# Moving the front normalisation to a body's first 17 units, reordering routes and tile list in the last body, and multiplying constants ahead of the first projections

**Trace summary.** One profiled execution on the slowest core, in us unless ns is written; L12 is line 12 of the kernel. 1 busy time (PEld: TensorE's weight loads), 2 busy tenths in 40 slices (PEclk: granted clock), 3 DMA queues, 4 the chain that ended last, 5 costly groups with the idle time before them and its releaser, 6 DMA issues.

```text
span 596.5 us, 11622 instructions
## 1 busy us (share of the span) xinstructions
PE 511.0 (86%) x3510; PEld 277.6 (47%) x3510; DVE 435.0 (73%) x1207; ACT 285.1 (48%) x536; POOL 328.8 (55%) x533
## 2 busy tenths in 40 slices
PE   0636989799989998999899989999999997897892
PEld 0323445345644554455445544554455452475671
DVE  3487777868886898789878987897778779256230
ACT  0030565447554755575456646653665455422220
POOL 4600388438646864686467656624672524437773
PEclk9986999899989999999999999997999899799896
DMA  5024423203321333133313231322132246546880
GB/s 137 16 87 129 163 79 84 60 2 82 81 80 62 81 83 98 49 82 82 99 43 86 83 104 34 89 74 93 32 90 73 96 72 127 166 139 221 286 283 14
DMA packets 47978, 57.32 MB, mean 96 GB/s; under 512 B 8737, under 2 KB 38848, under 8 KB 47784
## 3 DMA queue, kind: packets, MB, share of 16 engines
q1 hardware_dynamic: 40366, 41.09, 25.7%
q0 software_dynamic: 5968, 14.05, 6.5%
q10 hardware_dynamic: 1584, 1.44, 0.8%
HBM read 18.78 MB, written 15.94 MB: 58 GB/s over the span
## 4 chain that ended last, share of the span: by engine, by line
PE 52%; DVE 26%; issue 9%; ACT 4%; DMA 3%; POOL 2%; SPq 2%; POOLq 0%; ACTq 0%; DVEq 0%
PE ps L1080 11%; DVE negm L727 9%; PE ps L1174 8%; PE ps L1155 8%; PE ps L1137 7%; PE ps L1088 6%; PE ps L1420 3%; ACT probs L567 3%; PE ps L1140 2%; PE ps L1071 2%; PE ps L1117 2%; DVE xr L698 2%; DVE nv L688 2%; SPq L297 2%; DVE qk L720 2%
## 5 line engine op out<-in xcount | busy, mean ns | idle before, releaser
L727 DVE TENSOR_REDUCE negm<-ps 128x1 f32<-128x384 f32 (+3 forms) x352 | 218.2, 637 | 67.2 <-PE ps L1140 58.8
L567 ACT ACTIVATE probs<-ps 128x512 f32<-128x512 f32 (+1 forms) x352 | 189.5, 559 | 135.2 <-PE ps L1155 109.7
L441 POOL TENSOR_SCALAR_AFFINE_SELECT probs<-probs 128x128 f32<-128x128 f32 (+2 forms) x352 | 121.0, 352 | 199.5 <-ACT probs L567 191.2
L1137 PE MATMUL ps<-ks,qs 96*128 96x384 bf16 (+3 forms) x512 | 134.9, 309 | 8.6 <-DVE negm L727 8.5
L1155 PE MATMUL ps<-qs,ks 99*128 99x256 bf16 (+3 forms) x512 | 131.2, 308 | 7.3 <-ACT probs L567 7.2
L1174 PE MATMUL ps<-probs,vbuf 128*32 128x512 f32 (+3 forms) x1024 | 100.2, 465 | 2.1 <-POOL probs L441 2.1
L1155 PEld LDWEIGHTS ps<-qs,ks 99*128 99x128 bf16 x512 | 46.4, 99 | 79.6 <-ACT probs L567 36.1
L1140 PE MATMUL ps<-causal,idb 128*128 128x128 bf16 x384 | 83.2, 224 | 0.0
L1080 PE MATMUL ps<-xnT,wqk 128*128 128x512 f32 x128 | 71.0, 644 | 3.0 <-DVE qk L720 2.3
L1137 PEld LDWEIGHTS ps<-ks,qs 96*128 96x128 bf16 x512 | 48.3, 99 | 37.1 <-DVE negm L727 22.3
L521 ACT ACTIVATE xnT<-ps 128x256 f32<-128x256 f32 (+1 forms) x55 | 24.3, 447 | 74.6 <-PE ps L1407 46.6
(11 more groups left out here) (112 smaller groups left out, 590.0 us busy)
## 6 DMA issues: line engine op xcount, KB each, us to landing
qs<-parts SPq DMA_DIRECT2D x186, 64.0 KB
ks<-parts SPq DMA_DIRECT2D x176, 64.0 KB
qs<-routed_rows SPq DMA_DIRECT2D x20, 258.0 KB, 3.7
ks<-routed_rows SPq DMA_DIRECT2D x19, 258.0 KB, 3.6
routed_rows<-pad SPq DMA_DIRECT2D x9, 258.0 KB, 6.7
we<-in_w_exp SPq DMA_DIRECT2D x1, 2048.0 KB, 8.6
ks<-parts ACTq DMA_DIRECT2D x16, 64.0 KB
wqk<-in_w_qk SPq DMA_DIRECT2D x1, 512.0 KB, 3.7
```

Source lines behind the costliest of these rows:

```text
L441: nc.gpsimd.affine_select(out=v, in_=v, compare_op=ALU.is_ge, fill=zero, base=0, pattern=[[0, U2[k][2]], [1, P]], channel_multiplier=-1).t ...
L567: nc.scalar.activation(probs[:, n % RING, 0:w], ps[:, S2B + n % 2, 0:w], ACT.Exp, scale=HEAD_DIM ** -0.5).then_inc(exped.sem, 1)
L727: nc.vector.tensor_reduce(negm[:, g % 2, h0:h0 + n, i], ps[:, S1B + at % 3, 0:n * (i + 1) * P].rearrange("p (h w) -> p h w", h=n), AX.X, A ...
L1137: mm = pe.matmul(ps[:, bank, x_ * w:(x_ + 1) * w], q[0:TROWS, hd, i * P:(i + 1) * P], kk[0:TROWS, hd, 0:w], start=i > 0, stop=i == 0 and x ...
```

**Starting point.**

| what | value |
|---|---|
| time, median of 3 | 601.83 us (601.7 to 603.12) |
| the profiled execution's own time | 598.28 us |
| its span in the profile | 596.5 us |
| TensorE matmul busy | 511.0 us, 86% |
| VectorE busy | 435.0 us, 73% |
| ScalarE / GpSimd busy | 285.1 us / 328.8 us |
| mean granted TensorE clock | 0.952 of full speed |
| stretch 277 to 335 us (a middle body) | PE busy 54.74, DVE 48.82, ACT 33.54, POOL 37.28 of 58.00 us |
| stretch 0 to 20 us | PE busy 0.44 us, DVE 8.63 us |
| stretch 490 to 509 us (last body) | PE busy 12.77, DVE 17.57 of 19.00 us |

**Task.**

```python
def reference(x, L0_tok_weight, L0_attn_W_qkv, L0_attn_W_o, L0_ffn_gate_w, L0_ffn_expert_w):
    h = tok(x, L0_tok_weight)                 # x: (8, 512) ids; weight: (8000, 256), f32
    h = h + attn(layernorm(h), W_qkv, W_o)    # 16 heads of 16, rope, causal softmax
    h = h + ffn(layernorm(h), gate_w, expert_w)
    return h
# attn: q, k, v = split(x @ W_qkv.T); rope(q), rope(k)
#       softmax(where(causal, q @ k.T / sqrt(16), -inf)) @ v; then @ W_o.T
# ffn:  chosen = argmax(x @ gate_w.T); x + x @ expert_w[chosen].T     (8 experts of 256 x 256)
```

**Modification.** Four places are touched. The eleven pieces of the front normalisation of sequence s+2 go from units 16 to 37 of a body to units 0 to 17 (bodies 0 to 5 have them), and the back normalisation's later pieces go up to three units earlier. In the last body the four routes go from units 28 to 31 to units 31, 32, 34 and 35, the first tile list is worked out at unit 30, behind the division of unit 29, and no longer at unit 26 ahead of it, and the transposes and copies of tiles 0 to 3 and the first expert tile come later in the order. At the start TensorE multiplies constants (the pad of ones with the value buffer of ones) into a PSUM bank that is not read: eleven matmuls, then four more once the first four statistics are there. The memset of the pad is put first on VectorE for it.

```diff
+        WARM = (11, 4)
@@ gpsimd, body
-                        if t in ((28, 29, 30, 31) if last else (40, 41, 42, 43)):
-                            route(b, t - (28 if last else 40))
+                        if t in ((31, 32, 34, 35) if last else (40, 41, 42, 43)):
+                            route(b, (31, 32, 34, 35).index(t) if last else t - 40)
@@ scalar, body and end
-                    if t in (42, 43) and last:
-                        tile_T(t - 42)
+                    if t == 43 and last:
+                        tile_T(0)
             def end(s):
                 e = s.plus(1)
+                tile_T(1)
+                out_T(s, G - 1)
                 tile_T(2)
-                out_T(s, G - 1)
-                tile_T(3)
                 attn_T(e, 1)
-                for n in range(4, NT):
+                for n in range(3, NT):
                     tile_T(n)
@@ vector
+            nc.vector.memset(pad[:, :], 1.0).then_inc(pad_set.sem, 1)
             for p in range(2):
                 nc.vector.memset(vaug[p], 1.0).then_inc(s_init.sem, 1)
-            nc.vector.memset(pad[:, :], 1.0).then_inc(pad_set.sem, 1)
@@ vector, body
-                        for piece in {16: (0,), 17: (1,), 18: (2, 3), 24: (4, 5), 27: (6, 7), 30: (8,),
-                                      35: (9,), 37: (10,)}.get(t, ()):
+                        for piece in {0: (0, 1), 2: (2,), 3: (3,), 5: (4,), 7: (5, 6, 7), 8: (8,), 13: (9,),
+                                      17: (10,)}.get(t, ()):
                             if n.c < B:
                                 front_norm(n, piece)
@@ (back_norm, not last)
-                                {21: (0,), 22: (1,), 25: (2, 3), 26: (4, 5), 28: (6, 7), 31: (8,), 33: (9,),
-                                 34: (10,)}).get(t, ()):
+                                {21: (0,), 22: (1,), 24: (2, 3), 26: (4, 5), 27: (6, 7), 28: (8,), 30: (9,),
+                                 31: (10,)}).get(t, ()):
                             back_norm(b, piece)
@@ (at unit 26 of the last body: positions, back_norm pieces 5 to 10)
+                    if t == 30 and last:
                         first_tiles()
@@ tensor
             pe.sem_inc(aT_ps.sem, aT_ps.primed)
+            pe.wait_ge(pad_set.sem, 1)
+            pe.wait_ge(s_init.sem, 1)
+            for i in range(WARM[0] + WARM[1]):
+                if i == WARM[0]:
+                    pe.wait_ge(n_step[0].sem, n_step[0].at(Seq(0), T))
+                pe.matmul(ps[:, PVB, :], pad[:, 0:P], vbuf[:, 0:512], start=True, stop=True)
             pe.wait_ge(consts.sem, 16 * N_CONST)
@@ tensor, body
-                    if t in (41, 42) and last:
-                        turn_tile(t - 41)
                     if t == 43 and last:
-                        pe.wait_ge(ta_step.sem, N_TA)
-                        pe.wait_ge(we_rdy.sem, C)
-                        expert_tile(0)
+                        turn_tile(0)
@@ tensor, end
                 pv(s, G - 1, 2)
+                turn_tile(1)
+                pv(s, G - 1, 3)
+                pe.wait_ge(ta_step.sem, N_TA)
+                pe.wait_ge(we_rdy.sem, C)
+                expert_tile(0)
                 turn_tile(2)
-                pv(s, G - 1, 3)
                 pe.wait_ge(at_rdy.sem, at_rdy.at(s, 3))
                 turn_out(s, G - 1, misc(5))
                 expert_tile(1)
-                turn_tile(3)
                 pe.wait_ge(at_rdy.sem, at_rdy.at(s, G))
                 turn_rows(attn, misc(7), 1, aT_ps)
+                turn_tile(3)
                 expert_tile(2)
```

**Forecast.** TensorE was taken as nearly always the limit, its waits as the gain: 2.7 us at the start, 9 us in six bodies, 4.5 us in the last body. The sum, 16 us, takes 601.8 to 586 us, range 579 to 594 us.

**Outcome.** Run time went down by 3.0%.

| | before | after |
|---|---|---|
| time, median | 601.77 us (597.8 to 603.12, 4 runs) | 583.49 us (581.28 to 584.65, 4 runs) |
| ratio | | 0.9702, 95% interval 0.9648 to 0.9757 |
| span of the profiled execution | 596.5 us | 582.2 us |
| mean granted TensorE clock in it | 0.952 | 0.969 |

The change makes the kernel 18.3 us faster by the medians, 3%. The two profiled executions are 14.3 us apart. The kernel before was run again with the experiments, 19 and 17 times, with medians of 600.16 us and 599.1 us and single runs from 593 to 605 us; against these the kernel after stands 16.7 us and 15.6 us lower. Ratios leave out runs over 1.5% above the fastest of the same kernel, so where the kernel before had such runs they stand nearer to 1 than the medians do.

What follows compares the result with a forecast made beforehand.

Steps and rivals of the forecast that it cites:

- The start: Before the first scores: constants multiplied beforehand give back 2.3 us of projections and about 0.9 us of transposes, counted as 2.7 us.
- The half microsecond set aside: At the start: the four late matmuls of constants may hold up the transposes by about 0.5 us.
- The middle: Six bodies: about 5 us of front norm moves into VectorE's gaps, TensorE's late waits shrink, 9 us in all.
- of the 2.5 us of waits in a body 1.5 us stay won: Middle bodies: of TensorE's waits for split maxima (1.5 us) and row maxima (1.0 us), 1.5 us is gained per body.
- The last body: Waits of 2.06 us for masks and 2.89 us for a division go; 4.5 us gained and passed to the end.
- the tiles come later, but are needed later too: Last body: expert tiles put later cause no new loss, so the 4.5 us passes on to the end.

**Why the prediction was right in its sum and wrong in the middle.**

The forecast was 586 us with a range of 579 to 594 us, and the kernel took 583.49 us, down from 601.77 us. The main cause is the moved norm pieces: with them alone the kernel took 589.59 us against 600.16 us, 10.6 us less. The whole change is 18.3 us by the runs taken with it, and 16.7 us against the same 600.16 us. The last body's new order alone gave 3.2 us by the medians (596.95 us, not certain by its interval), and the constants ahead of the projections bring the first scores from 48.83 to 45.89 us.

**The start (forecast 2.7 us): right at the start itself, and for the reason given.** The prediction had TensorE work at half speed after its idle time, and constants multiplied beforehand give back 2.3 us of projections and 0.9 us of transposes. Before, TensorE's first work was at 19.56 us, and its first eight projection records took 6.06 us. With constants multiplied from 3.37 us on they take 3.70 us and the transposes 1.06 us instead of 1.94 us. The first scores come 2.9 us earlier, and body 0 starts 2.9 us earlier (57.93 us against 60.85 us). The half microsecond set aside for constants that hold up the transposes wasn't needed, as they ended 0.52 us ahead of them. That the gain reaches the end is likely but not shown clear of the spread: with all of the change but the constants the kernel took 585.74 us, 2.3 us more and measured at another time, and its profiled execution had the same span as that of the kernel after. The constants alone showed 1.5 us in the median, with an interval of the ratio that holds 1, because the runs of that kernel spread over 10 us.

**The middle (forecast 9 us, as 1.5 us in each of six bodies): right in size, wrong in every term.** The prediction moved some 5 us of VectorE work into gaps of the first 17 units, where VectorE did wait for TensorE, and took TensorE's waits late in the body as the gain. The step that failed is "of the 2.5 us of waits in a body 1.5 us stay won". A body at full clock went from 57.98 to 57.65 us, 0.3 us. The old waits did go, 1.5 us for the split maxima to 0.2 us. But moving the front norm to the first 17 units put it beside GpSimd's large subtractions. There a step on 128x4 values took 2.07 us instead of 0.16 us, and the normalised rows 3.43 us instead of 1.37 us, and TensorE got new waits of 0.8 us and 1.4 us behind them. I had added up VectorE's idle time and taken the moved work at its old duration. With the small step and the rows moved away from the subtractions these waits went and the kernel took 581.1 us, but a body was only 0.5 us shorter, since ScalarE and then TensorE wait behind the same subtraction.

The subtraction of GpSimd ran from 301.51 us for 2.13 us, and the small step, which began at 301.59 us, ended with it at 303.66 us. By the Trainium skill, page "SBUF — State Buffer", section "Who interferes with whom", VectorE and GpSimd share one port pair as an exclusive lock; an instruction of VectorE with two SBUF inputs contends with one of GpSimd that reads SBUF, and so does one in a two-port mode, which `tensor_scalar` can enter where its operands allow it. The trace agrees in that both the small step with two SBUF inputs (2.07 us) and the `tensor_scalar` of the rows (3.43 us) were held up beside such a subtraction; in which mode the rows ran it doesn't show.

What made up the 10.6 us of the moved norm pieces instead, by the traces:

- *Body 0, 2.5 us.* Before, the front norm's refinement stood at unit 30, beside the two additions of the identity to the expert weights on GpSimd, which only body 0 has. Timeline before, DVE, POOL and then PE:

```profile
100.97 2.92 DVE L686 TENSOR_TENSOR nv<-nv 128x4 f32<-128x4 f32 x1
103.93 3.56 DVE L688 SCALAR_TENSOR_TENSOR nv<-nv 128x4 f32<-128x4 f32 x1
```

```profile
101.50 2.37 POOL L449 TENSOR_TENSOR we<-we,idf 128x1024 f32<-128x1024 f32 x1
...
104.55 2.33 POOL L449 TENSOR_TENSOR we<-we,idf 128x1024 f32<-128x1024 f32 x1
```

```profile
108.26 0.39 PE L1137 MATMUL ps<-ks,qs 96*128 96x512 bf16 x1 [3.57 <-DVE negm L727]
...
109.31 1.08 PE L1174 MATMUL ps<-probs,vbuf 128*32 128x256 f32 x8
```

  Two steps of 0.16 us took 6.5 us, TensorE stood for 3.57 us, and soon after it the granted clock was at half (1.08 us for eight records that take 0.64 us otherwise). The move took the norm away from there; TensorE's wait for maxima in body 0 fell from 3.6 us to 0.9 us, and the body from 58.74 to 56.25 us, at a mean clock of 0.94 in both. It is the same contention that the move brought into the other bodies. In two other kernels with the moved norm body 0 had no low clock and took 54.7 and 54.8 us.
- *The clock in bodies 1 to 6.* In the profiled run before, the granted clock was at half for some microseconds near the end of bodies 1, 5 and 6, each time just after waits of 0.43 us and 1.0 to 1.5 us. Body 5 took 60.02 us and not 57.98 us for it. That these waits are the cause is shown by the kernel before with six matmuls of constants in the longer one: no low clock from body 1 to 6 in its trace, a mean granted clock of 0.959 to 0.968 over its runs against 0.940 to 0.964, a body still 57.98 us, and 597.25 us against 599.1 us, ratio 0.9952 (0.9917 to 0.9987). That is 1.9 us by the medians and 2.9 us by the means, although the constants cost 1.4 us in body 0, which has no such wait (60.10 us instead of 58.74 us), and 0.2 us in body 6. So the low clock of these bodies is worth an estimated 3.5 to 4.5 us; in the profiled run before it was 4.2 us. An estimate of 6 to 8 us, made before this run, was too high.
- *Body 6, 1.3 us without any clock.* This body has no front norm, and the kernel with the filled wait, at full clock, takes 67.55 us from there to unit 11 of the last body, 0.2 us of it by the constants, against 66.05 us with the norm pieces moved. The wait for maxima and their split at the end of it went (0.4 us and 1.0 us). Of the moved work only the back norm is in this body, so its earlier end did that.
- *Bodies 1 to 5 at full clock, 0.3 us each, 1.5 us.*

These make 8.8 to 9.8 us, and in the traces of the two kernels bodies 0 to 6 together are 9.5 us apart; the rest of the 10.6 us is within the spread of the runs. How much front and back pieces give apart in bodies 0 to 5 was not tried.

**The last body (forecast 4.5 us): the waits right, what follows them wrong.** The prediction had both waits go and the gain pass on to the end. The waits of 2.06 us for masks and 2.89 us for the division fell to nothing and to 0.33 us, and the stretch from unit 26 to 35 from 14.55 to 8.27 us, 6.3 us and so more than the two waits, since the clock had been at half behind them (0.75 in the mean of the stretch, 1.00 after). The step that failed is "the tiles come later, but are needed later too". The list of tiles was ready at 496.0 us, but GpSimd issued the last route only at 496.16 us, 2.85 us behind unit 35, where before it stood 4.26 us ahead of it. The first tile's load was issued at 500.60 us, and TensorE waited 1.86 us for it until 503.34 us and fell to half clock (2.07 us for an expert tile that takes 1.13 us). From unit 35 to the end the profiled run took 4.5 us more than before. With the last body's new order alone TensorE waited 1.45 us for the tile and the tile ran at half clock too; in two other kernels with this order it waited 1.3 and 1.5 us and the tile took 1.12 and 1.13 us, so the fall comes in some executions only. Over all traces the give-back is 2.7 us in the mean, so the last body nets 3.6 us, and 1.8 us in the profiled run.

That the sum came out near is in part luck. The middle gave 9.5 to 10.6 us against a forecast of 9 us, but by a stall in body 0 and a low clock that the prediction didn't have, where its own term, 1.5 us in each of six bodies, came to 0.3 us. The last body fell about 1 us short of its 4.5 us, which cancels against the middle.

**What to carry to other kernels.**

Before moving VectorE work into idle units, lay GpSimd's large instructions beside those units: here a step of 0.16 us took 2.07 us beside a subtraction of 2.13 us, where VectorE had looked free. Where rows show that TensorE's granted clock falls behind a wait, add to the wait what the matmuls behind it lose, and look at several runs, as the fall comes in some and not in others. When a wait is filled to test this, fill it only where it exists: in body 0 the constants found none and cost 1.4 us, which hid a part of what they gained. When work on the way to the next stage is put later to take away a wait, follow its result to the first consumer: here the tiles behind it were the next wait.

**What the runs showed of the hardware that wasn't expected.**

- The run-to-run spread of the kernel before goes with its clock. In 19 of its runs the time goes from 592.95 us at a mean granted clock of 0.964 to 604.22 us at 0.940. With the norm pieces moved (four runs, 0.961 to 0.971) the times span 3 us.
- TensorE fell from 2.4 to 1.2 GHz (granted clock 1.00 to 0.50) after idle times as short as 0.43 us and 1.48 us with 0.5 us of work between them, in body 5 of the kernel before; three other bodies with the same idle times kept 2.4 GHz. By the Trainium skill, page "TensorE: Matmul & The Clock Gate", section "What's actually happening", these are its two levels, and activity releases the lower one. The trace agrees on the two levels: the same group of eight records took 1.06 us at a granted clock of 1.00 and 1.94 us at 0.50.
- Beside a large instruction of GpSimd even the smallest one of VectorE can take microseconds. In the kernel before, two steps on 128x4 values took 2.92 us and 3.56 us beside additions of 128x1024 values that took 2.37 us and 2.33 us; alone such a step took about 0.16 us.
- Matmuls whose result nobody reads made the kernel faster: six of them, put into the wait near the end of each body, took 1.9 us off the median, although body 0 has no such wait.
